# One-hot rows with a gap, in groups of five, and transposes emptied by one engine, in a recommendation tower

## What was changed

The ten picked tables are taken in two groups of five where they were three groups of 4, 3 and 3. Each one-hot buffer has rows of 258 elements of which 256 are used; in the first phase the rows are laid one behind the other without the two spare elements. ScalarE alone copies the transposes to `cols`, where VectorE and ScalarE took turns. The order of VectorE's work in a phase is changed to fit, raw buffers now share their place with `cols`, `prod` shares its with `pairs_f`, and ten raw buffers are loaded ahead where eight were; the third buffer of the tile ring is no longer one of them.

```diff
-PICKED = [[(9, 4, 4)], [(1, 7, 3)], [(2, 9, 2), (23, 1, 1)]]
+PICKED = [[(1, 7, 3), (2, 9, 2)], [(9, 4, 4), (23, 1, 1)]]
+ROW = NS + 2
-RAWS = 8
+RAWS = 10
+GROUP_BANKS = 3
+        with nc.sbuf_tensor("raw_c", [P, RAWS - 4, VQ * D], F32) as raw_c:
+            pass
         cols = sb("cols", [P, TP, 2 * GT, SLOTS, 2], F32)
-        onehot = sb("onehot", [P, OH, WIDE, NS], F32R)
+        onehot = sb("onehot", [P, OH, WIDE, ROW], F32R)
...
-        def empty_batch(engine, copy, me, T, b):
+        def empty_batch(engine, copy, T, b):
...
-            copy(dst, src).then_inc(s_cols[me], 1)
+            copy(dst, src).then_inc(s_cols, 1)
...
+        def onehot_of(n, e, count):
+            if n == 0:
+                return onehot[0:VP, e % OH].rearrange("p x s -> p (x s)")[:, 0:count * NS].rearrange("p (x s) -> p x s", s=NS)
+            return onehot[0:VP, e % OH, 0:count, 0:NS]
...
-                if T == RING - 1:
-                    pool.wait_ge(s_lo, RAWS)
...
             def pick(n, k):
-                if n == 0:
-                    pe.wait_ge(s_lo, FIRST_OF[k] + len(IN_GROUP[k]))
...
+                        if n == 0 and q == 0:
+                            pe.wait_ge(s_lo, FIRST_OF[k] + x + 1)
...
-                                            onehot[0:VP, e % OH, x, :],
+                                            onehot_of(n, e, WIDE)[:, x, :],
...
                 pick(n, 0)
                 pick(n, 1)
-                pick(n, 2)
...
-                    if e > 0:
-                        dve.wait_ge(s_onehot, e)
-                    nc.vector.tensor_scalar(onehot[0:VP, e % OH, 0:count, :],
+                    nc.vector.tensor_scalar(onehot_of(n, e, count),
                                             ids_wide[0:VP, FIRST_OF[k]:FIRST_OF[k] + count, :],
                                             vocab_f[0:VP, q:q + 1], None, ALU.is_equal).then_inc(s_onehot, 1)
...
-                one_hot(n, 2, range(VQ))
-                empty_batch(dve, copy, V, T0, 1)
-                if n > 0:
-                    low_pairs(n - 1)
+                one_hot(n, 1, range(n == 0, 6))
+                if n > 0:
+                    low_pairs(n - 1, range(2))
+                one_hot(n, 1, range(6, VQ))
...
-                empty_batch(act, copy, S, T0, 0)
-                empty_batch(act, copy, S, T0, 2)
+                empty_batch(act, copy, T0, 0)
+                empty_batch(act, copy, T0, 1)
...
+                empty_batch(act, copy, T0, 2)
+                empty_batch(act, copy, T0, 3)
+                empty_batch(act, copy, T0, 4)
```

More of the change, by code:

```diff
@@ L76, in users_before @@
     return [j for j in range(i) if raw_of(j) == raw_of(i)]
-def batches_done(e, count):
-    return count // 2 if e == V else (count + 1) // 2
+GROUP_BANKS = 3
 FIRST_LAYER_BANK, H2_BANK, Y_BANK, PRODUCT_BANK = 0, 0, 1, 2
@@ L139, in dlrm_tower @@
         h1 = sb("h1", [P, 2, M1, NS], F32R)
+        w1 = sb("w1", [P, 2, 4, M1, P], F32R)
+        w2 = sb("w2", [P, 2, M1, M2, P], F32R)
         with nc.sbuf_tensor("ids_t", [P, 2, P], F16) as ids_t:
             pass
[L142 to L145, removed]
+        with nc.sbuf_tensor("pairs_f", [P, 3, NS], F32) as pairs_f:
             pass
         prod = sb("prod", [P, 2, COLS, GT], F32)
-        pairs_f = sb("pairs_f", [P, 3, NS], F32)
         with nc.sbuf_tensor("raw_a", [P, 2, VQ * D], F32) as raw_a:
+            pass
+        with nc.sbuf_tensor("ahead", [P, 2, NS], F32), nc.sbuf_tensor("h2", [P, M2, NS], F32) as h2:
             pass
@@ L187, in dlrm_tower @@
         s_tr = sem("s_tr")
-        s_cols = [sem("s_cols_v"), sem("s_cols_s")]
+        s_cols = sem("s_cols")
         s_prod_ps = sem("s_prod_ps")
@@ L210, in raw @@
             j = raw_of(i)
-            if j < 6:
-                return (raw_a, raw_b, raw_d)[j // 2][:, j % 2, :]
-            return arrived[:, RING - 1, VQ * (j - 6):VQ * (j - 5), :].rearrange("p a d -> p (a d)")
+            return raw_a[:, j] if j < 2 else raw_d[:, j - 2] if j < 4 else raw_c[:, j - 4]
         def raw_loads(i):
-            return sum(2 if j in (NX, NX + 1) or j < NX else 1 for j in users_before(i) + [i]) + (i == NX + 1)
+            return sum(3 if j == NX + 1 else 2 if j <= NX else 1 for j in users_before(i) + [i])
         def pieces(i):
@@ L243, in empty_products @@
                 engine.wait_ge(s_z, 64 * T)
+            else:
+                engine.wait_ge(s_ids_d, 32)
+            if T > 0 and T % TP == 0:
+                engine.wait_ge(s_pairs_lo, 3 * (T // TP))
             src = products(q)[0:64 + M].rearrange("r g (c p) -> r p c g", p=2)
@@ L251, in group_half @@
         def group_half(k, x):
-            return ps[:, 2 * k + x // 2, NS * (x % 2):NS * (x % 2) + NS]
+            return ps[:, GROUP_BANKS * k + x // 2, NS * (x % 2):NS * (x % 2) + NS]
+        def onehot_of(n, e, count):
+            if n == 0:
+                return onehot[0:VP, e % OH].rearrange("p x s -> p (x s)")[:, 0:count * NS].rearrange("p (x s) -> p x s", s=NS)
+            return onehot[0:VP, e % OH, 0:count, 0:NS]
         def h1_half(n, m):
@@ L295, in load_dense @@
             def load_dense(T):
-                if T == RING - 1:
-                    sp.wait_ge(s_lo, RAWS)
                 if T >= RING:
@@ L394, in pick @@
             def pick(n, k):
-                if n == 0:
-                    pe.wait_ge(s_lo, FIRST_OF[k] + len(IN_GROUP[k]))
-                elif k == 0:
+                if n > 0 and k == 0:
                     pe.wait_ge(s_h1_lo, M1 * (n - 1))
@@ L401, in pick @@
                         pe.wait_ge(s_y, n - 1)
-                else:
-                    for q in (2 * k - 2, 2 * k - 1):
+                if n > 0:
+                    for q in ((0,), (1, 2, 3))[k]:
                         pe.wait_ge(s_prod[q % 2 == 0], quarters_done(TP * n - 1, q))
@@ L425, in turn @@
                 else:
-                    e = V if i % 2 else S
-                    pe.wait_ge(s_cols[e], batches_done(e, i))
+                    pe.wait_ge(s_cols, i - 1)
                 for s in range(BATCHES[b][2]):
@@ L434, in multiply @@
                 if q == 0:
-                    for e in (V, S):
-                        pe.wait_ge(s_cols[e], batches_done(e, NB * (T + 1)))
+                    pe.wait_ge(s_cols, NB * (T + 1))
                     if T % TP == 0:
@@ L527, in _ @@
                 if n > 0:
-                    first_layer(n - 1, range(2, 4))
+                    first_layer(n - 1, range(2, 3))
                 turn(T0, 4)
+                if n > 0:
+                    first_layer(n - 1, range(3, 4))
                 for q in range(4):
@@ L580, in split_piece, with low_pairs @@
                 last.then_inc(s_lo, 1)
-            def low_pairs(n):
-                for k in range(3):
+            def low_pairs(n, ks):
+                for k in ks:
                     rows = slice(0, CHUNK_ROWS[k])
@@ L620, in _ @@
             split_piece(3)
+            split_piece(4)
             for n in range(PHASES):
@@ L624, in _ @@
                 if n == 0:
-                    split_piece(4)
                     split_piece(5)
                     split_piece(6)
-                one_hot(n, 1, range(VQ))
-                if n == 0:
+                    one_hot(0, 1, range(0, 1))
                     split_piece(7)
@@ L636, in _ @@
                     split_piece(11)
-                empty_batch(dve, copy, V, T0, 1)
-                if n > 0:
-                    low_pairs(n - 1)
[L640 to L644, removed]
+                else:
+                    low_pairs(n - 1, range(2, 3))
                 if n + 1 < PHASES:
                     one_hot(n + 1, 0, range(0, 1))
-                empty_products(dve, copy, V, T0, 3)
-                empty_batch(dve, copy, V, T1, 0)
+                if n > 0:
+                    low_h1(n - 1, 0)
+                    low_h1(n - 1, 1)
                 if n + 1 < PHASES:
                     one_hot(n + 1, 0, range(1, 2))
-                empty_batch(dve, copy, V, T1, 2)
+                if n > 0:
+                    low_h1(n - 1, 2)
+                    low_h1(n - 1, 3)
+                empty_products(dve, copy, V, T0, 1)
+                empty_products(dve, copy, V, T0, 3)
                 if n + 1 < PHASES:
-                    one_hot(n + 1, 0, range(2, 3))
-                empty_batch(dve, copy, V, T1, 4)
+                    one_hot(n + 1, 0, range(2, OH))
                 if n == 0:
@@ L664, in _ @@
                     empty_results(n - 1)
-                if n + 1 < PHASES:
-                    one_hot(n + 1, 0, range(3, OH))
                 empty_products(dve, copy, V, T1, 3)
                 low_dense(n)
-            low_pairs(PHASES - 1)
+            low_pairs(PHASES - 1, range(3))
             for m in range(M1):
@@ L693, in empty_picks @@
                     dst = cols[:, :, :, s0:s0 + (count - 1) * step + 1:step, :].rearrange("d t g x p -> d x (t g) p")
```

(29 more changed lines are left out.)

## The computation

```python
# ids [2048, 26], 26 tables of [vocab, 128], dense [2048, 128]; all float32
e = stack([tbl_f[ids[:, f]] for f in range(26)], axis=1)
combined = concatenate([dense[:, None, :], e], axis=1)            # [2048, 27, 128]
inter = einsum('bfd,bgd->bfg', combined, combined)[:, triu_i, triu_j]   # 351 pairs
z = concatenate([dense, inter], axis=1)
h = concatenate([z, dense], axis=1)                               # [2048, 607]
h = maximum(h @ W_top1 + b_top1, 0)                               # 512
h = maximum(h @ W_top2 + b_top2, 0)                               # 256
y = h @ W_top3                                                    # 1
```

## The kernel as it stood

| | |
|---|---|
| time, median of 3 | 398.42 us (398.05 to 399.69) |
| the profiled execution's own time | 397.92 us |
| its span | 396.1 us |
| TensorE matmuls busy | 334.3 us (84%) |
| VectorE busy | 216.0 us (55%) |
| ScalarE busy | 109.7 us (28%) |
| GpSimd busy | 279.2 us (70%) |
| mean granted clock of TensorE | 0.95 |
| chain of waits that ended last | GpSimd 70%, issue 20%, TensorE 5% |

### One profiled run, no edit

The page is one execution under the profiler, slowest core; times in us unless marked ns, Lnnn a source line. Parts: engine busy times, 40 slices in busy tenths (PEclk is TensorE's granted clock), DMA queues, the critical chain, the costliest instruction groups (busy, mean ns, idle before and its releaser), DMA issues.

```text
span 396.1 us, 10137 instructions
## 1 busy us (share of the span) xinstructions
PE 334.3 (84%) x4266; PEld 325.4 (82%) x4266; DVE 216.0 (55%) x375; ACT 109.7 (28%) x215; POOL 279.2 (70%) x263
## 2 busy tenths in 40 slices
PE   3386669997999959999999989998999799987556
PEld 2386558996999959999999879997999799986556
DVE  2789649834576335745576336834574348633212
ACT  4541532222313212123313321223212331141211
POOL 5888778777787777777787778777877778772000
PEclk9599889999999989999999989999999999999858
DMA  8974353442244232442344233332343233312120
GB/s 219 259 179 124 109 179 103 91 120 66 81 106 118 64 96 73 91 123 56 97 106 128 57 90 90 81 122 81 86 91 122 55 91 95 68 52 64 38 35 1
DMA packets 42052, 38.65 MB, mean 98 GB/s; under 512 B 31189, under 2 KB 33365, under 8 KB 42007
## 3 DMA queue, kind: packets, MB, share of 16 engines
q1 hardware_dynamic: 32361, 20.88, 19.4%
q0 software_dynamic: 8192, 16.79, 16.7%
q10 hardware_dynamic: 1453, 0.34, 0.4%
HBM read 32.39 MB, written 5.59 MB: 96 GB/s over the span
## 4 chain that ended last, share of the span: by engine, by line
POOL 70%; issue 20%; PE 5%; DMA 2%; ACTq 2%; DVE 0%; POOLq 0%; ACT 0%
POOL arrived L369 70%; PE ps L451 3%; ACTq L281 1%; PE ps L444 1%; DMA ids_all<-in_ids_dram 1%; DMA arrived<-in_tbl_dram,ids_all 1%; DMA z_scratch<-prod 1%; PE ps_tr L429 1%; PE ps L506 1%; ACTq L273 0%; POOLq L117 0%; DVE prod L245 0%; DVE h L673 0%; DVE pairs_t L586 0%; ACT pairs_t L705 0%
## 5 line engine op out<-in xcount | busy, mean ns | idle before, releaser
L369 POOL DMA_INDIRECT arrived<-in_tbl_dram,ids_all x256 | 278.4, 1087 | 79.8 <-issue 77.7
L411 PE MATMUL ps<-onehot,table 125*128 125x256 f32 x1280 | 158.4, 286 | 12.9 <-DVE table L579 8.8
L411 PEld LDWEIGHTS ps<-onehot,table 125*128 125x128 f32 x1280 | 156.4, 194 | 13.9 <-DVE table L579 13.5
L568 DVE TENSOR_SCALAR onehot<-ids_wide,vocab_f 125x768 fp32r<-125x768 f16 (+1 forms) x192 | 129.6, 675 | 27.7 <-PE ps L411 12.8
L238 DVE COPY cols<-ps_tr 128x384 f32<-128x384 f32 (+1 forms) x40 | 24.5, 613 | 66.4 <-PE ps_tr L429 66.2
L444 PE MATMUL ps<-cols 128*52 128x52 f32 x2048 | 55.1, 214 | 5.7 <-issue 4.4
L444 PEld LDWEIGHTS ps<-cols 128*52 128x52 f32 x2048 | 52.4, 129 | 8.8 <-issue 5.9
L429 PE MATMUL ps_tr<-ident,arrived 128*128 128x128 f32 x272 | 40.9, 288 | 21.4 <-DMA arrived<-in_tbl_dram,ids_all 17.0
L429 PEld LDWEIGHTS ps_tr<-ident,arrived 128*128 128x128 f32 x272 | 32.4, 147 | 23.6 <-DMA arrived<-in_tbl_dram,ids_all 17.9
L451 PE MATMUL ps<-pairs_t,w 120*128 120x256 f32 (+1 forms) x288 | 42.1, 296 | 9.4 <-DVE pairs_t L586 9.4
L695 ACT COPY cols<-ps 128x1024 f32<-128x1024 f32 (+3 forms) x32 | 23.7, 768 | 92.9 <-PE ps L411 92.9
(11 more groups left out here) (44 smaller groups left out, 94.5 us busy)
## 6 DMA issues: line engine op xcount, KB each, us to landing
z_scratch<-prod SPq DMA_DIRECT2D x62, 84.5 KB
ids_wide<-ids_scratch SPq DMA_DIRECT2D x7, 640.0 KB
arrived<-in_tbl_dram,ids_all POOLq DMA_INDIRECT x256
raw_a<-in_tbl_dram SPq DMA_DIRECT2D x4, 448.0 KB
arrived<-in_r_dense_features_dram SPq DMA_DIRECT2D x16, 64.0 KB, 2.6
raw_b<-in_tbl_dram SPq DMA_DIRECT2D x2, 448.0 KB
raw_d<-in_tbl_dram SPq DMA_DIRECT2D x2, 448.0 KB
arrived<-in_tbl_dram SPq DMA_DIRECT2D x2, 448.0 KB
```

The costliest lines, as they stand in the source:

```text
L369: pool.indirect_dma_start(arrived[:, T % RING, a, :], None, tables[f], bass.IndirectOffsetOnAxis(ids_all[:, T, f:f + 1], 0)).then_inc(s_ro ...
L411: last = nc.tensor.matmul(group_half(k, x), table[0:VP, FIRST_OF[k] + x, part, q * D:(q + 1) * D], onehot[0:VP, e % OH, x, :], start=(q == ...
L568: nc.vector.tensor_scalar(onehot[0:VP, e % OH, 0:count, :], ids_wide[0:VP, FIRST_OF[k]:FIRST_OF[k] + count, :], vocab_f[0:VP, q:q + 1], No ...
```

## On the chip

Faster: a run takes 4.3% less time than it did.

The changed kernel takes 382.05 us (median of 4 runs, 379.20 to 383.55); the kernel before took 399.06 us beside it. The ratio is 0.957, 95% interval 0.951 to 0.963. The profiled execution took 383.55 us with a span of 381.6 us, 14.5 us under the span before.

The account below looks back on a forecast made before the run. GpSimd's gathers and TensorE were taken to carry the kernel, with TensorE the bound after the change. 398.4 less 17 (waits) and 3 (clock), plus 7 (starving for one-hots), gave about 385.5 us; range 376 to 394.

Parts of the forecast that it names:

- gathers bound the kernel before: GpSimd's back-to-back gathers, some 356 of 396 us; after the first phase 1.39 us falls to 1.25, ending about 31 us earlier.
- TensorE would become the bound: After the gathers speed up, TensorE's work of roughly 41 us a phase limits the kernel, so not all gain is seen.
- About 17 us of waits: TensorE's waits for gathered rows, 17.0 us in seven places, were what it could give back.
- the sum: The forecast's total over the whole kernel: 398.4 - 17 - 3 + 7, about 385.5 us.
- counted as nothing: The transposes' copies move to ScalarE, which is 28% busy; no time was put on this.
- The 3 us for a steadier clock: On TensorE, somewhat more than its 17 us of waits given back through steadier clock; 3 us in the total.
- The price of slower one-hots: On VectorE, 1.4 to 1.5 us per 1280-element one-hot; TensorE starves about 1 us a phase, 7 us in all.
- the first phase would keep its waits: The first phase keeps its present one-hots and early waits; no change in time was put on it.
- The strongest way to the other side: Gapped one-hots take 1.7 us or more, TensorE starves over 3 us each phase, ending near 405 us; slower overall 0.06.

## Review

### Why the prediction was right, and where its sizes were off

The forecast was 385.5 us (376 to 394); 382.05 us was measured. The main cause of the gain is that one-hots whose rows have a gap of two elements no longer hold up GpSimd's gathers. With the gap alone taken out of the changed kernel it took 428.2 us, 46 us more; the rest of the change, without the gap, is 7.6% slower than the kernel before. The gap needs the rest as well: put into the kernel before, for its groups of three tables alone, it gave 415.9 us, 4.4% slower.

- The step that gathers bound the kernel before, and that they would fall to 0.94 us beside one-hots, held. Their mean from 86 to 320 us went from 1061 to 945 ns. Its size was off. The forecast had GpSimd end 31 us earlier, from a mean that took in the slow first phase; 32 gathers went from 43.9 to 40.1 us in the steady phases, and the last one ends at 335.8 us where it ended at 359.7, 23.9 us earlier.
- The step that TensorE would become the bound held for the chain that ended last (70% GpSimd before, then 44% TensorE and 27% VectorE), and phases shrank from 43.7 to 41.3 us. Its reason was in part wrong. It put TensorE's own work at 41 us a phase; with VectorE writing only three of five rows, phases without a wait for gathered rows took 39.4 us, under GpSimd's 40. TensorE's phase is the longer one because 1.8 us of its 41.2 are spent waiting for one-hots.
- "About 17 us of waits" was the right size for the wrong set. Behind the first phase the waits for gathered rows went from 14.8 to 0.2 us, but in the first phase they rose from 2.2 to 7.0 us, so they fell by 9.8 us in all. Another 9.9 us came from waits that the sum had left out: those for the low parts of the pairs went from 9.4 to 4.0 us, and the idle time before the pair products from 5.7 to 1.2 us. Both were as low in every kernel run with the new orders and ScalarE's copies, with the gap or without it, and as high in both with the old ones. So this part of the change, which was counted as nothing, gave some 1.4 us a phase.
- The 3 us for a steadier clock stay open. TensorE's mean granted clock in the steady stretches is 1.00, where it was 0.96 in two of six, and its work other than the pick matmuls took 3.5 us less. Over the whole execution the mean went only from 0.95 to 0.96, and no run separates the clock's part.
- The price of slower one-hots was mis-sized. It was put at 1.4 to 1.5 us for a one-hot and 1 us a phase, 7 us in all. They take 1.54 us, and the pick stage grew by 1.8 us a phase, some 12 us over seven phases. Twelve one-hots at 0.04 to 0.14 us more than was put make 0.5 to 1.7 us a phase, so that alone can be the difference. With only three of five rows written, the pick stage fell from 21.1 to 19.2 us and the kernel took 375.1 us, 6.9 us less; not more, because GpSimd's 40 us a phase is the next limit. That this is so near the 7 us of the sum is luck.
- That the first phase would keep its waits was not quite right: its wait for gathered rows rose by 4.8 us, its gathers were slower, and the kernel after begins its second phase 2.8 us later than the kernel before. Which of the changed things in that phase did it was not tried.
- The strongest way to the other side, one-hots of 1.7 us or more that starve TensorE, did not come, but it is a real one. In the kernel before, with the gap given to its groups of three alone, gathers ran at 0.94 us beside those one-hots and the time still rose to 415.9 us, since 1.01 us for a one-hot of three starves matmuls that need 0.73 us. Five rows spread the fixed part of a one-hot over ten matmuls (1.54 us against 1.24 us), which the four made ahead nearly cover.

So the main mechanism was foreseen, and the nearness of the number is in part luck: the waits for rows were overrated, other waits left out and the waiting for one-hots underrated, and together these come out within 3.5 us of the forecast. What was not tried is how much the regrouping, the new orders and ScalarE's copies each give once the gap is there.

### What to carry to other kernels

When GpSimd issues back to back and sets the end, look at how long one issue takes beside each kind of VectorE instruction, and not only at how busy VectorE is: a slower form of an off-path instruction can be the faster kernel. Then price the slower form against its reader, for the stage in which they run together and with what is made ahead; make each instruction wide enough that its fixed part is shared. Small periodic instructions on one engine can lock another's instructions into step: without the gap, gathers of 0.94 us took two whole periods of the one-hots, 2.40 us with the issue gap, four or five times in a row in each steady phase. And when the first bound is lifted, small waits elsewhere, 0.76 and 0.63 us a phase here, begin to count.

### What the runs showed of the hardware

- A one-hot without the gap can delay a gather by much more than its share of time. Of 768 elements, in close succession, it cost 0.2 us a gather (1.15 against 0.94 us); of 1280 elements, one every 1.20 us, it cost 1.16 us (2.10 against 0.94 us), though VectorE was idle for a quarter of the time.
- The length of one one-hot of n elements follows two straight lines: 620 ns for 768 and 880 ns for 1280 without the gap, 0.51 ns an element; 1012 and 1536 ns with it, 1.02 ns an element. Both have about 0.23 us of fixed time (620 - 768 x 0.51 = 228; 1012 - 768 x 1.02 = 229), so the gap doubles the time per element and adds nothing else. A third length bears it out: 1024 elements without the gap took 0.75 us, and the line gives 228 + 1024 x 0.51 = 750 ns.
- In the first phase gathers were slow beside another instruction as well, the subtraction of two SBUF tiles that splits the tables. From the timeline of before, in two places where a gather meets no one-hot:

```profile
13.93 2.35 DVE L579 TENSOR_TENSOR table<-raw_b,table 125x1024 fp32r<-125x1024 f32 x2
15.13 1.97 POOL L369 DMA_INDIRECT arrived<-in_tbl_dram,ids_all  x1 [0.30 <-issue]
...
33.65 2.35 DVE L579 TENSOR_TENSOR table<-raw_a,table 125x1024 fp32r<-125x1024 f32 x2
33.72 1.96 POOL L369 DMA_INDIRECT arrived<-in_tbl_dram,ids_all  x1 [0.30 <-issue]
```

Beside two subtractions in a row a gather takes 1.96 or 1.97 us in place of 0.94 us. No run took them away, so this is read from the traces and not shown by an experiment. The Trainium skill, "SBUF — State Buffer", section "Who interferes with whom", says that a VectorE instruction with two SBUF inputs contends with a GpSimd instruction that reads SBUF; the gather takes its row numbers from an SBUF tile, and this trace is in line with that.
